# Attention by random features inside a graph network: value halves stacked in one product, key sums on VectorE, feature high parts on ScalarE, and weight low parts on GpSimd

**Profile.** How to read it: one execution, slowest core, us unless ns; L and a number is a source line. 1 busy time by engine, 2 the same in 40 slices (tenths; PEclk the granted TensorE clock), 3 DMA queues, 4 the chain that set the end, 5 groups by cost and what they waited for, 6 DMA issues and landing times. The chain is left out here.

```text
span 1473.1 us, 25239 instructions
## 1 busy us (share of the span) xinstructions
PE 1409.8 (96%) x9776; PEld 1338.7 (91%) x9778; DVE 753.0 (51%) x1523; ACT 605.8 (41%) x1334; POOL 311.5 (21%) x349
## 2 busy tenths in 40 slices
PE   6999999999999899999999999859999999999996
PEld 5899999999999899999999999859999999977774
DVE  7687562131413366766766766612231223267787
ACT  3388421121322466766766766511111212214444
POOL 2011000000000337448358356220000000000012
PEclk9999999999999999999999999979999999999999
DMA  9241632232413502212212203666031222473313
GB/s 241 46 100 34 214 108 77 78 107 73 141 56 103 147 8 82 64 33 82 61 36 82 61 18 125 216 174 175 22 97 32 85 70 60 131 224 99 84 57 112
DMA packets 138930, 140.39 MB, mean 95 GB/s; under 512 B 41177, under 2 KB 126083, under 8 KB 138446
## 3 DMA queue, kind: packets, MB, share of 16 engines
q1 hardware_dynamic: 133707, 119.93, 27.7%
q0 software_dynamic: 5120, 19.06, 4.5%
HBM read 94.77 MB, written 44.19 MB: 94 GB/s over the span
## 5 line engine op out<-in xcount | busy, mean ns | idle before, releaser
L1335 ACT ACTIVATE att_feat<-att_ps_z,att_neg_max 125x256 f32<-125x256 f32 x320 | 132.9, 479 | 98.5 <-DVE att_neg_max L1457 52.3
L1457 DVE TENSOR_REDUCE att_neg_max<-att_ps_z 125x2 f32<-125x512 f32 x160 | 103.3, 683 | 55.1 <-PE att_ps_z L1582 54.1
L1278 POOL TENSOR_TENSOR att_k_lo<-att_feat,att_k_hi 125x512 fp32r<-125x512 f32 x80 | 108.4, 1373 | 5.2 <-ACT att_k_hi L1344 2.0
L1933 PE MATMUL sage_ps_a<-late_p,late_adj 125*125 125x256 f32 x400 | 96.5, 281 | 0.0
L1935 PE MATMUL sage_ps_a<-late_p,late_adj 125*125 125x256 f32 x400 | 96.4, 281 | 0.0
L1847 ACT ACTIVATE sage_mean<-sage_ps_a,all_inv_col 125x256 f32<-125x256 f32 x40 | 19.0, 476 | 183.0 <-PE sage_ps_a L1935 183.0
L144 PE MATMUL sage_ps_p<-late_wn_hi,turned_hi 128*125 128x256 f32 x272 | 77.4, 285 | 15.5 <-DVEq L1907 15.5
L144 PE MATMUL sage_ps_s<-late_ws_hi,turned_hi 128*125 128x256 f32 x320 | 90.0, 281 | 1.8 <-DVE sage_mid L1894 1.4
L144 PE MATMUL sage_ps_p<-graph_wide_hi,turned_hi 128*125 128x256 f32 x320 | 89.8, 281 | 0.7 <-PEq L157 0.7
L145 PE MATMUL sage_ps_p<-graph_wide_lo,turned_hi 128*125 128x256 f32 x320 | 89.8, 281 | 0.0
L145 PE MATMUL sage_ps_s<-late_ws_lo,turned_hi 128*125 128x256 f32 x320 | 89.8, 281 | 0.0
(11 more groups left out here) (334 smaller groups left out, 4500.8 us busy)
## 6 DMA issues: line engine op xcount, KB each, us to landing
sage_raw_f<-in_L_ffn_w SPq DMA_DIRECT2D x16, 512.0 KB, 4.1
adj_dram<-graph_adj SPq DMA_DIRECT2D x1, 5468.8 KB
late_adj<-adj_dram POOLq DMA_DIRECT2D x5, 1093.8 KB, 9.1
att_raw_v<-v SPq DMA_DIRECT2D x8, 625.0 KB
oT_hi<-att_att_hi SPq DMA_DIRECT2D x40, 125.0 KB, 1.7
oT_lo<-att_att_lo SPq DMA_DIRECT2D x40, 125.0 KB, 1.9
sage_x_in<-in_x SPq DMA_DIRECT2D x40, 125.0 KB
mid<-sage_mid SPq DMA_DIRECT2D x40, 125.0 KB
```

Of the source, the lines that this page charges most:

```text
L1278: nc.gpsimd.tensor_tensor(k_lo[0:M, t % 2, :], feat[0:M, t % 2, :], k_hi[0:M, t % 2, :].bitcast(F32), ALU.subtract).then_inc(k_ready, 1)
L1335: last = nc.scalar.activation(feat[0:M, t % 2, h * NF:(h + 1) * NF], ps_z[t % 2][0:M, h * NF:(h + 1) * NF], ACT.Exp, bias=neg_max[0:M, t % ...
L1457: nc.vector.tensor_reduce(neg_max[0:M, t % 2, :], ps_z[t % 2][0:M, :].rearrange("p (h f) -> p h f", h=2), AX_X, ALU.max, negate=True).then ...
L1933: pe.matmul(ps_a[t % 2][0:M, 0:PW], adj[0:M, t // 2, a, of(t)], p_hi[a], start=(a == 0), stop=False)
```

**Timings so far.**

- time, median of 3 runs: 1478.74 us (1475.42 to 1481.17)
- the profiled execution, its own time: 1474.94 us
- its span, mean granted clock: 1473.1 us, 0.989
- TensorE busy: 1409.8 us (96%)
- VectorE busy: 753.0 us (51%)
- ScalarE busy: 605.8 us (41%)
- GpSimd busy: 311.5 us (21%)

**Task.**

```python
xn = layernorm(x)
# graph: two layers, h @ W_self + (mean over edges of h) @ W_neigh + b, relu between
# attention:
q, k, v = split(xn @ w_qkv)                  # 16 heads
feature = lambda z: exp(z - max(z, axis=-1))
q_prime, k_prime = feature(q @ proj), feature(k @ proj)      # (head, 1250, 256)
kv    = einsum('bhtf,bhtd->bhfd', k_prime, v)
k_sum = sum(k_prime, axis=2)
z     = 1 / (einsum('bhtf,bhf->bht', q_prime, k_sum) + 1e-6)
out   = einsum('bhtf,bhfd,bht->bhtd', q_prime, kv, z)
x = x + graph(xn, src, dst) + out @ w_out + b_out
x = x + ffn(layernorm(x))                    # quantised, with a depthwise convolution
```

**Patch.** Per key tile the six products with the values become four: the value's high and low parts stand side by side as 128 stationary columns, so that one product per head with `k_hi` gives both, in the lower and the upper 64 rows of `ps_kv`; the product with `k_lo` stays as it was, without the column of ones. The two halves are added when `ps_kv` is turned, by a product with two stacked identities (`pick`) in place of a transpose. The key sum is made by VectorE, which adds up `feat` in the PSUM bank `ps_t[0]` (last into `k_sum`), and is turned by a product with ones. All `k_hi` are made by ScalarE; the low parts of the weights move from VectorE to GpSimd. At the joints: two PSUM banks outlive the stages, and the first third of the first key product runs at the end of the first graph layer; the first adjacency loads are issued by SyncE in place of GpSimd; the load of the next layer's weights comes two pairs later; and pieces of `fill` change their places among the last attention products.

```diff
@@ sage0 @@
-        ps_p = [m.bank(f"ps_p{i}") for i in range(2)]
+        ps_p = kept_banks
...
+            pe.wait_ge(next_ready, 1)
+            for k in range(KC):
+                out = ps_p[1][:, 0:WIDTH[0]]
+                pe.matmul(out, next_hi[:, k, :], xT_hi[:, k, cols(0)], start=(k == 0), stop=False)
+                pe.matmul(out, next_hi[:, k, :], xT_lo[:, k, cols(0)], start=False, stop=False)
+                pe.matmul(out, next_lo[:, k, :], xT_hi[:, k, cols(0)], start=False, stop=(k == KC - 1))
@@ attention, SyncE @@
+            sp.wait_ge(z_done, HP * 2 * NT)
+            for i in range(ADJ_EARLY):
+                spread_dma(sp, adj[:, i, :, :].bitcast(F32), adj_dram[:, :, 2 * i * M:2 * (i + 1) * M], adj_in[i])
@@ attention, GpSimd @@
+            def low_w(n, hp):
+                pool.wait_ge(w_hi_ready[n], hp + 1)
+                nc.gpsimd.tensor_tensor(w_lo[n][:, :, :], raw[n][:, :, :], w_hi[n][:, :, :].bitcast(F32),
+                                        ALU.subtract).then_inc(w_ready[n], 1)
...
-                if t % 2 == 0:
-                    pool.wait_ge(feat_ready, hp * (2 * NT) + (t + 3))
-                    pool.wait_ge(kv_added, hp * NT + (t + 1))
-                    nc.gpsimd.tensor_copy(k_hi[0:M, 0, :], feat[0:M, 0, :]).then_inc(k_even_ready, 1)
-                    pool.wait_ge(k_even_ready, hp * STEPS + (t // 2 + 1))
-                else:
-                    pool.wait_ge(k_odd_ready, hp * STEPS + (t // 2 + 1))
+                pool.wait_ge((k_even_ready, k_odd_ready)[t % 2], hp * STEPS + (t // 2 + 1))
...
+                    if s == 3 and hp + 1 < HP:
+                        low_w("k", hp + 1)
...
+                    low_w("q", hp + 1)
...
-            pool.wait_ge(z_done, HP * 2 * NT)
-            pool.wait_ge(g_done["q"], HP * CT)
-            for i in range(ADJ_EARLY):
-                spread_dma(pool, adj[:, i, :, :].bitcast(F32), adj_dram[:, :, 2 * i * M:2 * (i + 1) * M], adj_in[i])
@@ attention, ScalarE @@
-            def odd_top(hp, t):
+            def top(hp, t):
                 act.wait_ge(feat_ready, hp * (2 * NT) + (t + 3))
                 act.wait_ge(kv_added, hp * NT + (t + 1))
-                nc.scalar.copy(k_hi[0:M, 1, :], feat[0:M, 1, :]).then_inc(k_odd_ready, 1)
+                nc.scalar.copy(k_hi[0:M, t % 2, :], feat[0:M, t % 2, :]
+                               ).then_inc((k_even_ready, k_odd_ready)[t % 2], 1)
...
                     features(hp, 2 * s, 2 * s)
+                    top(hp, 2 * s)
                     features(hp, 2 * s + 1, 2 * s + 1)
@@ attention, VectorE @@
+            def add_k(hp, t):
+                dve.wait_ge(feat_ready, hp * (2 * NT) + (t + 3))
+                if t:
+                    dve.wait_ge(k_summed, hp * NT + t)
+                if t == NT - 1 and hp:
+                    dve.wait_ge(kv_turned, hp)
+                to = k_sum if t == NT - 1 else ps_t[0]
+                if t == 0:
+                    nc.vector.tensor_copy(to[0:M, :], feat[0:M, 0, :]).then_inc(k_summed, 1)
+                else:
+                    nc.vector.tensor_tensor(to[0:M, :], ps_t[0][0:M, :], feat[0:M, t % 2, :], ALU.add).then_inc(k_summed, 1)
...
-                    if s == 3 and hp and not last:
-                        split_w("k", hp + 1)
...
-                        if s == 2:
-                            split_w("q", hp + 1)
@@ attention, TensorE @@
-                for n, (l, r) in enumerate(((v_hi, k_hi), (v_lo, k_hi), (v_hi, k_lo))):
-                    if n == 2:
-                        pe.wait_ge(k_ready, hp * NT + (t + 3))
-                    for h in range(2):
-                        at = slice(h * NF, (h + 1) * NF)
-                        last = pe.matmul(ps_kv[0:VW, at], l[0:M, t, h, :], r[0:M, t % 2, at],
-                                         start=(t == 0 and h == 0 and n == 0), stop=(t == NT - 1 and n == 2),
-                                         skip_group_check=True)
+                for h in range(2):
+                    at = slice(h * NF, (h + 1) * NF)
+                    pe.matmul(ps_kv[:, at], v[0:M, t, h, :], k_hi[0:M, t % 2, at], start=(t == 0 and h == 0),
+                              stop=(t == NT - 1), skip_group_check=True)
+                pe.wait_ge(k_ready, hp * NT + (t + 3))
+                for h in range(2):
+                    at = slice(h * NF, (h + 1) * NF)
+                    last = pe.matmul(ps_kv[0:HD, at], v[0:M, t, h, 0:HD], k_lo[0:M, t % 2, at], start=False,
+                                     stop=(t == NT - 1), skip_group_check=True)
                 last.then_inc(kv_added, 1)
...
                 for f in range(4):
-                    last = pe.transpose(ps_o[:, f * VW:(f + 1) * VW], kvT[:, f * P:(f + 1) * P], ident[0:VW, 0:VW])
+                    part = slice(f * P, (f + 1) * P)
+                    pe.matmul(ps_o[:, f * VW:f * VW + HD], kvT[:, part], pick[:, 0:HD], start=True, stop=True)
+                    last = pe.matmul(ps_o[:, f * VW + HD:(f + 1) * VW], k_sum[0:M, part], pick[0:M, HD:VW], start=True,
+                                     stop=True)
...
-                        elif s >= STEPS - EARLY:
+                        elif s > STEPS - EARLY:
                             fill(s - (STEPS - EARLY), 0, KC // 2)
...
+                        if s == STEPS - EARLY:
+                            fill(0, 0, KC // 2)
                         fill(s - (STEPS - EARLY), KC // 2, KC)
...
-            gemm("k", 0, 0, CT * KC, start_up=True)
+            pe.sem_inc(g_done["k"], 1)
+            gemm("k", 0, KC, (CT - 1) * KC, start_up=True)
...
+            fill(EARLY, 0, KC // 2)
             multiply(HP - 1, 3)
+            fill(EARLY, KC // 2, KC)
             multiply(HP - 1, 4)
-            for t in range(EARLY, FILL):
+            for t in range(EARLY + 1, FILL):
                 fill(t, 0, KC)
```

More of the change, by code:

```diff
@@ L733, in stage_sage0 @@
 def stage_sage0(nc, space, before, w_neigh, w_self, bias, ffn_w1T, ffn_w2T, xT_hi, xT_lo, adj, adj_dram, wide, inv_col,
-                ident, ones_r, unit_w, hT_hi_dram, hT_lo_dram, w1T_dram, w2T_dram, w_next):
+                ident, ones_r, unit_w, hT_hi_dram, hT_lo_dram, w1T_dram, w2T_dram, w_next, kept_banks):
     with ExitStack() as stack:
@@ L791, in stage_sage0 @@
         next_hi_ready = m.sem("next_hi_ready")
+        next_ready = m.sem("next_ready")
         f_in = m.sem("f_in")
@@ L1000, in _ @@
                     dve.wait_ge(next_hi_ready, 1)
-                    nc.vector.tensor_tensor(next_lo, next_raw, next_hi.bitcast(F32), ALU.subtract)
+                    nc.vector.tensor_tensor(next_lo, next_raw, next_hi.bitcast(F32), ALU.subtract).then_inc(next_ready, 1)
                     for t in range(CT):
@@ L1099, in stage_attention @@
                     hT_hi_dram, hT_lo_dram, next_raw, w_next, wn_hi, wn_lo, p_parts, v_out, h_out, k_first, adj,
-                    adj_dram):
+                    adj_dram, kept_banks):
     with ExitStack() as stack:
@@ L1118, in stage_attention @@
         qf_lo = space.sb("qf_lo", [P, 2, 4, PAIR], F32R)
-        kvT = space.sb("kvT", [VW, 2 * NF], F32)
+        kvT = space.sb("kvT", [P, 2 * NF], F32)
         kv_hi = space.sb("kv_hi", [P, 4, P], F32R)
@@ L1124, in stage_attention @@
         raw_v = space.sb("raw_v", [P, NT, 2, HD], F32)
-        v_hi = space.sb("v_hi", [P, NT, 2, VW], F32R)
-        v_lo = space.sb("v_lo", [P, NT, 2, VW], F32R)
+        v = space.sb("v", [P, NT, 2, 2 * HD], F32R)
+        v_hi, v_lo = v[:, :, :, 0:HD], v[:, :, :, HD:2 * HD]
         raw_p = space.sb("raw_p", [P, 2 * NF], F32)
@@ L1132, in stage_attention @@
         att = space.sb("att", [P, PAIR], F32)
-        ps_g = [m.psum(f"ps_g{i}", [P, BANK]) for i in range(2)]
+        pick = space.sb("pick", [P, VW], F32)
+        k_sum = space.sb("k_sum", [P, 2 * NF], F32)
+        ps_g = kept_banks
         ps_z = [m.psum(f"ps_z{i}", [P, BANK]) for i in range(2)]
@@ L1160, in stage_attention @@
         k_ready = m.sem("k_ready")
+        k_summed = m.sem("k_summed")
         kv_added = m.sem("kv_added")
@@ L1212, in _ @@
             load_w("k", 1)
-            sp.dma_start(next_raw[:, :, :], panel(w_next, 0, PW)).then_inc(next_in, 16)
             for hp in range(HP):
+                if hp == 2:
+                    sp.dma_start(next_raw[:, :, :], panel(w_next, 0, PW)).then_inc(next_in, 16)
                 if hp + 1 < HP:
@@ L1263, in split_v @@
                 pool.wait_ge(kv_added, hp * NT + 2)
-                nc.gpsimd.tensor_copy(v_hi[0:M, :, :, 0:HD], raw_v[0:M, :, :, :]).then_inc(v_hi_ready, 1)
+                nc.gpsimd.tensor_copy(v_hi[0:M, :, :, :], raw_v[0:M, :, :, :]).then_inc(v_hi_ready, 1)
                 pool.wait_ge(v_hi_ready, hp + 1)
-                nc.gpsimd.tensor_tensor(v_lo[0:M, :, :, 0:HD], raw_v[0:M, :, :, :], v_hi[0:M, :, :, 0:HD].bitcast(F32),
+                nc.gpsimd.tensor_tensor(v_lo[0:M, :, :, :], raw_v[0:M, :, :, :], v_hi[0:M, :, :, :].bitcast(F32),
```

(76 more changed lines are left out.)

**Outcome.** New time over old: 1.0039, so close to no change.

The changed kernel takes 1483.19 us (median of 6, 1482.34 to 1488.86) against 1478.92 us before (median of 6). The ratio is 1.0039, 95% interval [1.0026, 1.0053]: slower by about 4 us, where 1452 us were forecast.

A forecast was written before the change was run, and what follows sets the result against it. TensorE, busy 99.79 of 100 us amid the attention, was taken to set the pace; the terms -19.2 + 3 - 4.5 - 9 - 3 + 6 = -26.7 us gave 1452 us, range 1438 to 1468.

The forecast's parts named there:

- The products saved on TensorE: Amid the attention: two of six products of a key tile go, 0.12 us each on 80 tiles, 19.2 us less.
- The joints between the stages: Before the first key product and before the second graph layer: waits of TensorE shrink, about 4.5 and 9 us less.
- The new way of turning kv adds 32 small float32 products; I put them at 3 us.: Turning of kv in the attention: 32 added small float32 products on TensorE, 3 us more.
- In the k halves each has some 4 to 5.5 us of work in a step that shrinks to about 4.7 us. I give back 6 us.: Attention's k halves: a tighter chain through VectorE, ScalarE and GpSimd, 6 us more.
- the chain through ScalarE: K steps: ScalarE, held in order, stalls TensorE 1 us in each of 40; barrier stays 15.5 us; 1495 us, slower 0.03.
- I count only 9 us of the wait as gained: Before the second graph layer: adjacency loads issued by SyncE should not hold the barrier; 9 us of 15.5 gained.
- It fills that hole: about 4.5 us less: Before the first key product: its third that runs ahead fills TensorE's 4.2 us wait, about 4.5 us less.
- Moving pieces of fill saves ... 3 us.: Pieces of fill moved: saves TensorE's 2.2 us wait and a little more, 3 us less.

**Why the prediction was wrong.**

**The main cause.** The products saved on TensorE were real, but their time was paid out again on the same engine and in new waits. The value product has four passes per key tile in place of six: 0.47 us in place of 0.72, about 19 us less over 80 tiles. Against it stand three costs. The new turning of kv costs 10.2 us (with the old turning put back alone the kernel took 1472.98 in place of 1483.19 us). TensorE waits 9.2 us for GpSimd's low part of the key weights. And it waits another 5.6 and 3.6 us for the features and for `k_lo`, of which the kernel before had 2.9 and none. A k half, which should have fallen from 27.3 to 24.9 us, fell to 27.0, and a q half rose from 28.5 to 29.8. The joints between the stages, forecast to give 13.5 us, gave about 4 in the end. Added up, -19.2 - 3.9 + 10.2 + 9.2 + 2.7 + 3.6 is +2.6 us, against the 4.3 us measured between the medians. That the sum comes out near is no proof of each wait's price: when the 9.2 us wait was taken away, only 2.8 us came back.

**"The new way of turning kv adds 32 small float32 products; I put them at 3 us."** This term was mis-sized, by a factor of three to four. Sixty-four products took the place of 32 transposes, and a float32 product is recorded as two passes here, each with its own weight load, a transpose as one: the four passes a pair became 16. Two passes took 0.25 us with 64 moving columns and 0.20 us with 2; a transpose of 66 columns took about 0.06 us. So the turn took 1.70 us in place of 0.21 in seven pairs, and 3.28 in place of 0.40 in the last, where the granted clock was 0.50: 13.3 us more by the traces, 10.2 by the run without it. The number of stationary columns is not what tells the two turns apart, as both have 128. The Trainium skill, page "TensorE: Matmul & The Clock Gate", section "LDWEIGHTS (loading the stationary operand)", puts a weight load at its columns divided by 1.2, in ns, whatever its rows, which makes an estimate of 107 ns for 128 columns. The mean of the 16 new passes, 0.106 us, is near that, but the four old ones came every 0.06 us with as many columns, so the trace does not bear the figure out as the price of every load. What sets the pass of two moving columns at 0.1 us is not shown.

**"In the k halves each has some 4 to 5.5 us of work in a step that shrinks to about 4.7 us. I give back 6 us."** The direction was right, and the chain through ScalarE was named, but the engine that stopped TensorE most was GpSimd, which the sum gave no price. Its low part of the key weights (2.38 us) was put at the fourth step of the k half. GpSimd is busy 21% of the whole span and 53 to 55% amid the attention, so as a sum it has time; but in the place looked at it goes from one instruction to the next for over 9 us before the low part is done, and that was 1.3 us on average and at most 1.8 us after TensorE wanted it, in 7 pairs. Made earlier, where GpSimd stood 2.33 us, the wait fell to 1.0 us in all, but only 2.8 us were gained (1480.35 us), as waits for the features rose from 5.6 to 9.6 us. Made by VectorE, as before the change, the kernel took 1492.89 us, 10 us more, with 14.3 us of waits for the features. VectorE's spare time before, 31 of 100 us, was an average; the additions of the key sums (0.70 us for each tile) take it at the very steps where a maximum is next on the chain, and ScalarE's waits for maxima rose from 52.3 to 72.8 us with the change, and to 80.2 us with the weights on VectorE too. No run took the additions off VectorE, so that their own price stays open.

**"I count only 9 us of the wait as gained"** before the second graph layer. The wait fell by 7.1 us, from 15.5 to 8.4, so the mechanism was seen rightly: with these loads issued by GpSimd the stage's end waits for them. But SyncE's queue then holds the loads of the layer's own weights and tiles behind 2.2 MB of adjacency. The first product with the self weights came 16.4 us after the layer's first product, not 13.6, and a later one waited 6.5 us for `sage_mid`, of which 1.4 were there before; in that stretch a store and a load were held up for 5.66 and 2.63 us at their issue. The longer wait also cost clock: in the 5 us behind it the granted clock was 0.50, and 1.00 both in the kernel before and with the loads on GpSimd, where the wait was 2.0 us. With the loads put back on GpSimd alone the kernel took 1483.87 us, the same as the changed kernel within 1 us. The step that failed was to stop the sum at the barrier: this term is zero in place of 9 us.

**"It fills that hole: about 4.5 us less"** at the first joint. This was right: the wait fell from 4.2 to 1.2 us, and the first key projection began 3.9 us earlier. No run isolates it.

**"Moving pieces of fill saves ... 3 us."** The 2.2 us wait became 0.9 and that of 1.7 us for the outputs became 0.3, so 2.7 us of waits went. Yet the stretch from the last pair's first query projection to the stage's last product took 2.2 us more (45.9 against 43.7). The turning of kv accounts for 2.9 us there, and the granted clock stayed at 0.50 for about 10 us in place of 3.4. With the old turning put back the stretch took 43.3 us. No run moved the pieces of fill back, so the term itself is not shown.

**A term that was missing.** The load of the next layer's weights was moved into the third pair. There it shares the DMA with that pair's loads: a store's issue took 4.82 us in place of 1.75, GpSimd waited 4.76 us for a store before it could split the next output, and TensorE waited 1.95 us for `k_lo` in that pair alone. Its k half took 31.1 us against 27.3 before, and 27.7 to 30.1 us in the runs that altered other parts. That it is this load is read from the trace; it was not moved back in a run.

```profile
617.55 4.82 SPq L1210 DMA_DIRECT2D oT_hi<-att_att_hi  x1
...
626.72 0.39 POOL L1275 CAST att_att_hi<-att_att 128x250 fp32r<-128x250 f32 x1 [4.76 <-DMA oT_lo<-att_att_lo]
```

**What stays open.** With GpSimd's low part of the key weights made early and the old turning together the kernel took 1468.66 us, 10 us under the kernel before, while the saved products and the first joint alone should give 23. The rest lies in part in the waits named here (features 10.3 us, `k_lo` 4.2 us in that run) and in the third pair; how they share the gap was not separated. Nor was the four-product form run without the other parts, so that the 19 us are from the distances in the traces. The features of a key tile also wait in the code for the addition of the tile two before, as both use the same buffer; no wait of ScalarE in the trace is put down to an addition.

**What to carry to other kernels.**

When TensorE is saturated, a product saved is worth its time only if nothing new on TensorE pays for it and each engine meets its next deadline: lay out one period, step by step, and look for the engine that has no gap before the moment its result is wanted, whatever its busy share. Count a small float32 product by its passes, each with its weight load, and not by the columns it moves; do not price it by a transpose. Look at an engine's busy share in the stretch that changes, as the share of the whole span hides how full it is there. A transfer taken off a barrier goes into another queue: follow what stands behind it until the first wait that moved, and see what the clock does after that wait.

**What the hardware showed that was not expected.**

- A float32 product of two moving columns took nearly the time of one with 64: 0.20 us against 0.25 for its two passes, both with 128 stationary columns. A float32 transpose of 66 columns, recorded as one pass with 128 stationary columns too, took about 0.06 us.
- The end of the stage waits for transfers that GpSimd issued and not for those of SyncE: TensorE stands 15.5 and 17.2 us with GpSimd, 8.4 us with SyncE, whose last issue ended at 975.34 us. The layer began at 976.57 with the DMA engines still moving 246 GB/s from 975.34 on; in the kernel before they moved nothing over the last 1.4 us before the stage ended (972.0 to 973.4).
- During the 15.5 us at rest the granted clock fell to 0.50, the lower level of 1.2 GHz, and over the 14 us behind it was 0.87. After the shorter wait it was 0.83 over 16 us, with another gap in it: the shorter rest gave no faster start.
- The clock also fell behind a wait of 6.55 us inside the second layer: 0.50 in the next 5 us, with 23 products in place of 42. Behind waits of 1.95 and 3.38 us at the same place, in two other runs, it was 1.00.
